# One first transfer for table and half a group, and four single chunks at the end

## The diff under test

The parameter table, the factors of a group of four chunks and the samples of two chunks become one first transfer into the head of the ring's buffer. The other two chunks of that group are zeros, written by GpSimd, so 23 full groups follow, and four single chunks stand at the end instead of two. VectorE and GpSimd write the zeros and ones of the start between them. ScalarE squares 5/8 of a group and VectorE 3/8, the row sums first. The squares of the last group go through `square_products` into the accumulator of the embedding between the products of single chunks 1 and 2; before, they went into `fin` as 32 matmuls of 128 columns in the tail. ScalarE squares the single chunks 1 and 2, VectorE the chunks 0 and 3; GpSimd squares none. `sums` is multiplied before the last quarter of the first layer.

```diff
-ROW = XW + GROUP * W
-
-FIRST = ROW // 2
+ROW = GW + XW
 RING = 4
 LAPS = 6
 
+
 GROUPS = LAPS * RING
-assert GROUPS * GROUP + 2 == CHUNKS
-ENDS = 2
-SQUARES = ((0, XW // 2), (XW // 2, XW))
+HEAD = 2
+ENDS = 4
+assert (GROUPS - 1) * GROUP + HEAD + ENDS == CHUNKS
+
+SHARE = XW * 5 // 8
...
+C_ALL = C_END + ENDS * W
+FIRST = C_ALL + GW + HEAD * B
...
+            sp.dma_start(xw[:, 0:FIRST], first).then_inc(loaded[0], 16)
+            for n in range(1, GROUPS):
                 if n >= RING:
                     sp.wait_ge(embedded, n - RING + 1)
                     sp.wait_ge(act_squared, n - RING + 2)
                     sp.wait_ge(dve_squared, n - RING + 2)
-                if n == 0:
-                    sp.dma_start(xw[:, 0, 0:FIRST], groups[0, :, 0:FIRST]).then_inc(first_loaded, 16)
-                    sp.dma_start(xw[:, 0, FIRST:ROW], groups[0, :, FIRST:ROW]).then_inc(loaded[0], 16)
-                    sp.dma_start(par[:, :], params).then_inc(par_loaded, 16)
-                else:
-                    sp.dma_start(xw[:, n % RING, :], groups[n]).then_inc(loaded[n % RING], 16)
+                sp.dma_start(slot_row(n % RING, 0, ROW), groups[n - 1]).then_inc(loaded[n % RING], 16)
...
         def _(pool):
-            nc.gpsimd.memset(pick[:, :], 0.0).then_inc(cleared, 1)
-            nc.gpsimd.memset(ones[:, :], 0.0).then_inc(cleared, 1)
-            nc.gpsimd.memset(zeros[:, :], 0.0).then_inc(inits_set, 1)
-            pool.wait_ge(cleared, 2)
-            nc.gpsimd.memset(pick[0:1, ONE_LIN:ONE + 1], 1.0).then_inc(inits_set, 1)
-            nc.gpsimd.memset(ones[0:1, :], 1.0).then_inc(inits_set, 1)
-            nc.gpsimd.memset(sq[:, RING - 1, 0:XW // 2], 0.0).then_inc(act_squared, 1)
-            nc.gpsimd.memset(sq[:, RING - 1, XW // 2:XW], 0.0).then_inc(dve_squared, 1)
+            nc.gpsimd.memset(samples(0, HEAD * B, XW), 0.0).then_inc(rest_zeroed, 1)
+            nc.gpsimd.memset(gz[:, EARLY, :], 0.0).then_inc(g_done, 1)
             nc.gpsimd.memset(gz[:, 0:EARLY, :], 0.0).then_inc(squares_used, EARLY)
-            nc.gpsimd.memset(gz[:, EARLY, :], 0.0).then_inc(g_done, 1)
-            pool.wait_ge(end_loaded[1], 16)
-            nc.gpsimd.tensor_tensor(sqe[:, 1, :], xe[:, 1, :], xe[:, 1, :], ALU.mult).then_inc(last_squared, 1)
+            nc.gpsimd.memset(sq[:, RING - 1, SHARE:XW], 0.0).then_inc(dve_squared, 1)
...
-            a, b = SQUARES[0]
-            act.wait_ge(first_loaded, 16)
+            act.wait_ge(rest_zeroed, 1)
+            act.wait_ge(act_squared, 1)
             with act.Fori(0, LAPS) as lap:
                 for r in range(RING):
                     act.wait_ge(loaded[r], (lap + 1) * 16)
                     act.wait_ge(squares_used, lap * RING + r + 1)
-                    nc.scalar.activation(sq[:, r, a:b], xw[:, r, a:b], ACT.Square).then_inc(act_squared, 1)
-            act.wait_ge(embedded, GROUPS + 2)
+                    nc.scalar.activation(sq[:, r, 0:SHARE], samples(r, 0, SHARE), ACT.Square).then_inc(act_squared, 1)
+
+            for t in (1, 2):
+                act.wait_ge(end_loaded[t], 16)
+                nc.scalar.activation(sqe[:, t, :], xe[:, t, :], ACT.Square).then_inc(end_squared, 1)
+            act.wait_ge(embedded, GROUPS + 1)
...
-            dve.wait_ge(par_loaded, 16)
-            end_factors = par[:, C_END:C_ALL].rearrange("p (c k) -> p c k", k=W)[:, :, 0:E]
-            factor_squares(fsqe[:, :, :], end_factors).then_inc(end_fsq, 1)
+            nc.vector.memset(zeros[:, :], 0.0).then_inc(inits_set, 1)
+            nc.vector.memset(pick[:, :], 0.0).then_inc(pick_cleared, 1)
+            nc.vector.memset(ones[:, :], 1.0).then_inc(inits_set, 1)
+            dve.wait_ge(pick_cleared, 1)
+            nc.vector.memset(pick[:, ONE_LIN:ONE + 1], 1.0).then_inc(inits_set, 1)
+            nc.vector.memset(sq[:, RING - 1, 0:SHARE], 0.0).then_inc(act_squared, 1)
+
+            dve.wait_ge(loaded[0], 16)
+            factor_squares(fsqe[:, :, :], factors(par[:, C_END:C_ALL])).then_inc(end_fsq, 1)
             dve.wait_ge(end_fsq, 1)
             nc.vector.tensor_reduce(ge[:, :], fsqe[:, :, :], AX_X, ALU.add).then_inc(end_g, 1)
 
-            dve.wait_ge(first_loaded, 16)
+            dve.wait_ge(rest_zeroed, 1)
             dve.wait_ge(g_done, 1)
-            a, b = SQUARES[1]
+            dve.wait_ge(dve_squared, 1)
             with dve.Fori(0, LAPS) as lap:
                 for r in range(RING):
                     dve.wait_ge(loaded[r], (lap + 1) * 16)
                     dve.wait_ge(squares_used, lap * RING + r + 1)
                     slot = fsq[:, r, :].rearrange("p (c k) -> p c k", k=E)
-                    factor_squares(slot, factors(r)).then_inc(fsq_done, 1)
-                    square(sq[:, r, a:b], xw[:, r, a:b])
+                    factor_squares(slot, factors(slot_row(r, 0, GW))).then_inc(fsq_done, 1)
                     dve.wait_ge(fsq_done, lap * RING + r + 1)
                     sums_at = gz[:, r, :].rearrange("p (c k) -> p c k", k=ROWS)[:, :, W]
                     nc.vector.tensor_reduce(sums_at, slot, AX_X, ALU.add).then_inc(g_done, 1)
+                    x = samples(r, SHARE, XW)
+                    nc.vector.tensor_tensor(sq[:, r, SHARE:XW], x, x, ALU.mult).then_inc(dve_squared, 1)
+
+            def scaled(out, a, t, b, op):
+                return nc.vector.scalar_tensor_tensor(out=out, in0=a, scalar=ge[:, t:t + 1], in1=b, op0=ALU.mult, op1=op)
+
             dve.wait_ge(end_loaded[0], 16)
             dve.wait_ge(end_g, 1)
-            nc.vector.scalar_tensor_tensor(out=sqe[:, 0, :], in0=xe[:, 0, :], scalar=ge[:, 0:1], in1=xe[:, 0, :],
-                                           op0=ALU.mult, op1=ALU.mult).then_inc(end_squared, 1)
-
+            scaled(part[:, 0, :], xe[:, 0, :], 0, xe[:, 0, :], ALU.mult).then_inc(part_done, 1)
+            dve.wait_ge(end_squared, 1)
+            dve.wait_ge(part_done, 1)
+            scaled(part[:, 1, :], sqe[:, 1, :], 1, part[:, 0, :], ALU.add).then_inc(ends_added, 1)
+            dve.wait_ge(end_loaded[3], 16)
+            scaled(sqe[:, 3, :], xe[:, 3, :], 3, xe[:, 3, :], ALU.mult).then_inc(last_squared, 1)
...
-            dve.wait_ge(end_squared, 1)
-            dve.wait_ge(last_squared, 1)
-            nc.vector.scalar_tensor_tensor(out=sqe[:, 2, :], in0=sqe[:, 1, :], scalar=ge[:, 1:2], in1=sqe[:, 0, :],
-                                           op0=ALU.mult, op1=ALU.add).then_inc(ends_added, 1)
...
+            def end_products(t):
+                pe.wait_ge(end_loaded[t], 16)
+                return by_quarters(emb, W, par[:, C_END + t * W:C_END + (t + 1) * W], xe[:, t, :])
...
-            pe.wait_ge(par_loaded, 16)
-            for t in range(ENDS):
-                pe.wait_ge(end_loaded[t], 16)
-                by_quarters(emb, W, par[:, C_END + t * W:C_END + (t + 1) * W], xe[:, t, :]).then_inc(embedded, 1)
-
-            def group_squares(c):
-                row_product(fin, lambda q: squares_weights(RING - 1, c)[:, W:ROWS],
-                            lambda q: sq[:, RING - 1, c * B + q * BLOCK:c * B + (q + 1) * BLOCK])
...
+            def first_layer(q):
+                pe.wait_ge(emb_copied[q], 1)
+                dense(h1[q], 0, C_W1, H1, emb_sb[:, quarter(q)]).then_inc(h1_done, 1)
+
+            def second_layer(q):
+                pe.wait_ge(h1_relu[q], 1)
+                dense(h2_bank[q // 2], q % 2 * H2, C_W2, H2, h1_sb[:, quarter(q)]).then_inc(h2_done, 1)
+
+            end_products(0)
+            end_products(1)
             pe.wait_ge(act_squared, GROUPS + 1)
             pe.wait_ge(dve_squared, GROUPS + 1)
             pe.wait_ge(g_done, GROUPS + 1)
-            group_squares(0)
-            group_squares(1)
+            square_products(RING - 1)
+            end_products(2)
+            end_products(3).then_inc(embedded, 1)
+
+
+            pe.wait_ge(ends_added, 1)
+            row_product(fin, lambda q: par[:, C_ONE:C_ONE + 1], quarters(part[:, 1, :]))
+            pe.wait_ge(end_g, 1)
+            pe.wait_ge(end_squared, 2)
+            row_product(fin, lambda q: ge[:, 2:3], quarters(sqe[:, 2, :]))
+            first_layer(0)
+            first_layer(1)
+            first_layer(2)
+            pe.wait_ge(emb_copied[3], 1)
+            row_product(sums, lambda q: par[:, C_SUMS:C_SUMS + 2], quarters(emb_sb), 2).then_inc(sums_done, 1)
+            first_layer(3)
             for q in range(TILES):
-                pe.wait_ge(emb_copied[q], 1)
-                dense(h1[q], 0, C_W1, H1, emb_sb[:, quarter(q)]).then_inc(h1_done, 1)
-            row_product(sums, lambda q: par[:, C_SUMS:C_SUMS + 2], quarters(emb_sb), 2).then_inc(sums_done, 1)
-            for q in range(TILES):
-                pe.wait_ge(h1_relu[q], 1)
-                dense(h2_bank[q // 2], q % 2 * H2, C_W2, H2, h1_sb[:, quarter(q)]).then_inc(h2_done, 1)
-            group_squares(2)
-            group_squares(3)
-            pe.wait_ge(ends_added, 1)
```

(114 more changed lines are left out.)

## The computation

```python
# input_data 512 x 12500 (f32), factors 12500 x 16, W1 128 x 16, W2 64 x 128, W3 1 x 64
x_reg = input_data @ W_lin.T + b_lin
emb = input_data @ factors
sum_squared = jnp.square(emb.sum(axis=1))
squared_sum = (jnp.square(input_data) @ jnp.square(factors)).sum(axis=1)
h = jax.nn.relu(emb @ W1.T + b1)
h = jax.nn.relu(h @ W2.T + b2)
dnn_out = h @ W3.T + b3
x = x_reg + 0.5 * (sum_squared - squared_sum)[:, None] + dnn_out
return (0.5 + jax.nn.sigmoid(x) * 5.0).squeeze()
```

## Where the time went without the edit

| | |
|---|---|
| time, median of 3 runs | 75.22 us (74.9 to 75.61) |
| profiled execution: its time, its span | 75.39 us, 73.6 us |
| busy share of the span: TensorE, VectorE, ScalarE, GpSimd | 72%, 54%, 40%, 7% |
| chain that ended last: DMA of the groups | 72% of the span |
| DMA read | 26.65 MB |
| the first 16 group-square matmuls into `fin`, behind the last chunk | 0.62 us |

### Its profile

How to read it: one execution, slowest core, us unless ns; L and a number is a source line. 1 busy time by engine, 2 the same in 40 slices (tenths; PEclk the granted TensorE clock), 3 DMA queues, 4 the chain that set the end, 5 groups by cost and what they waited for, 6 DMA issues and landing times.

```text
span 73.6 us, 1395 instructions
## 1 busy us (share of the span) xinstructions
PE 53.0 (72%) x515; PEld 11.2 (15%) x515; DVE 39.4 (54%) x81; ACT 29.1 (40%) x35; POOL 5.0 (7%) x14
## 2 busy tenths in 40 slices
PE   0439999667866966786697679669766966879950
PEld 0111111100101010011101001100100110015920
DVE  0004585467448546744854684476458447649920
ACT  6205055145325513531552354155235414526520
POOL 7940000000000000000000000000000000005000
PEclk9999999999999999999999999999999999999999
DMA  1899999999999999999999999999999999970000
GB/s 14 281 408 367 409 405 419 437 432 428 419 419 437 432 423 409 428 428 428 409 432 428 423 409 432 423 423 414 432 419 432 409 432 419 417 303 2 9 0 1
DMA packets 4041, 26.67 MB, mean 362 GB/s; under 512 B 452, under 2 KB 584, under 8 KB 1096
## 3 DMA queue, kind: packets, MB, share of 16 engines
q1 hardware_dynamic: 4040, 26.65, 87.9%
HBM read 26.65 MB, written 0.00 MB: 362 GB/s over the span
## 4 chain that ended last, share of the span: by engine, by line
DMA 72%; DVE 12%; PE 8%; SPq 2%; issue 2%; ACT 0%; DVEq 0%
DMA xw<-groups 72%; DVE sq L211 9%; PE emb L256 3%; PE fin L256 3%; DVE fsq L208 2%; PE h L315 2%; SPq L160 1%; SPq L158 1%; SPq L157 1%; SPq L156 1%; ACT sig L203 0%; PE emb L315 0%; DVEq L225 0%; DVE y L251 0%; PE sums L256 0%
## 5 line engine op out<-in xcount | busy, mean ns | idle before, releaser
L191 ACT ACTIVATE sq<-xw 128x1024 f32<-128x1024 f32 x24 | 25.4, 1060 | 39.1 <-DMA xw<-groups 39.1
L256 PE MATMUL emb<-sq,gz 128*18 128x512 f32 x192 | 26.6, 624 | 15.5 <-DVE gz L231 13.6
L211 DVE TENSOR_TENSOR sq<-xw 128x1024 f32<-128x1024 f32 x24 | 29.2, 1218 | 0.0
L256 PE MATMUL emb<-xw 128*17 128x512 f32 x192 | 26.2, 613 | 0.0
L208 DVE SCALAR_TENSOR_TENSOR fsq<-xw 128x64 f32<-128x64 f32 x24 | 5.4, 226 | 24.7 <-DMA xw<-groups 24.5
L256 PEld LDWEIGHTS emb<-sq,gz 128*18 128x18 f32 x192 | 4.0, 97 | 37.0 <-ACT sq L191 33.3
L256 PEld LDWEIGHTS emb<-xw 128*17 128x17 f32 x192 | 3.7, 98 | 18.1 <-DMA xw<-groups 17.2
L180 POOL TENSOR_TENSOR sqe<-xe 128x512 f32<-128x512 f32 x1 | 1.0, 1039 | 62.5 <-DMA xe<-ends 62.5
L231 DVE TENSOR_REDUCE gz<-fsq 128x4 f32<-128x64 f32 x24 | 5.1, 214 | 0.0
L208 DVE SCALAR_TENSOR_TENSOR fsqe<-par 128x32 f32<-128x32 f32 x1 | 0.2, 194 | 6.3 <-DMA par<-params 6.3
L259 PE MATMUL emb<-ones,pick 32*128 32x512 bf16 x1 | 0.6, 604 | 2.4 <-POOL ones L174 2.4
(11 more groups left out here) (39 smaller groups left out, 12.2 us busy)
## 6 DMA issues: line engine op xcount, KB each, us to landing
xw<-groups SPq DMA_DIRECT2D x23, 1058.0 KB, 8.7
xw<-groups SPq DMA_DIRECT2D x2, 529.0 KB, 4.2
xe<-ends SPq DMA_DIRECT2D x2, 256.0 KB, 9.1
par<-params SPq DMA_DIRECT2D x1, 119.0 KB, 4.6
out<-y SPq DMA_DIRECT2D x1, 2.0 KB
```

The source lines that it names most:

```text
L191: nc.scalar.activation(sq[:, r, a:b], xw[:, r, a:b], ACT.Square).then_inc(act_squared, 1)
L211: nc.vector.tensor_tensor(dst, src, src, ALU.mult).then_inc(dve_squared, 1)
L256: return nc.tensor.matmul(acc, weights, data, start=False, stop=True, skip_group_check=True)
```

## A guess before measuring

The prediction took the stream of the table to bound the kernel. From 75.22 us it subtracted 0.2 us for the stream's end and 0.35 us for the tail, giving about 74.65 us, range 74.0 to 75.2.

## Measured

Run time stayed within half a per cent, down by 0.38%.

The changed kernel takes 75.02 us (median of 20 runs, 74.7 to 75.29) against 75.27 us for the kernel before, timed in the same rounds. The ratio is 0.9962, with a 95% interval of 0.995 to 0.9975: faster by 0.19 to 0.38 us. The profiled execution has a span of 73.3 us (before: 73.6) and took 75.06 us.

A forecast was written before the change was run, and what follows sets the result against it.

The forecast's parts named there:

- an earlier end of the stream: Stream of the table: the last chunk's landing moves from 66.96 to about 66.75 us, worth 0.2 us.
- a shorter tail: Work after the last landing: fewer operations there, less later square products and an extra VectorE end square, 0.35 us net.
- The front: Start of the stream: parameters' small rows lose about 0.39 us; packing them into the first transfer returns about half, 0.2 us.
- The loop: Group loop: engines have slack, so the 5/8 split and order of squares cost nothing; 2.56 us a group.
- the end operation between the sums and `line`: Tail, VectorE: a 0.73 us addition holds `line` 0.4 us; the change does it before the layers.
- the later square products: Tail, TensorE: the last group's products between single chunks end the last chunk's product perhaps 0.15 us later after its landing.
- GpSimd out of the way: Tail: VectorE's first end square takes 1.42 us beside GpSimd's square, the same shape later 0.73; the change drops GpSimd's square.
- The feared case: Tail: three chained VectorE end operations at 1.42 us instead of 0.73 hold the ReLUs about 1 us; time about 75.7 us.

## Afterwards

### Why the prediction was right in direction and wrong in size

The prediction forecast 74.65 us, 0.2 us from an earlier end of the stream and 0.35 us from a shorter tail; the ratio of 0.9962 means 0.29 us in all. The direction and the range held, the size did not. The step that failed in the sum is the tail's 0.35 us, of which 0.09 came. The main cause of what was measured: one transfer in place of two halves and a table of small rows let the stream run 0.51 us ahead by group 1, the new places in the last work took 0.19 us off the time from the first copy of the accumulator to the sigmoid (less 0.10 us that the copy starts later after the last landing), and 0.26 us went back in the loop, because the table moved the ring to SBUF addresses at which a group takes 2.574 us instead of 2.562.

**The front: right in kind, too small.** The prediction took half of the 0.39 us that the stream lost while the parameters moved. The gain was 0.51 us beyond the bytes that only moved to the end. About 0.29 us of it were there by the end of the third microsecond, which the prediction did not look at: the second and third moved 71 and 322 KB instead of 38 and 233. What is left, about 0.2 us, is close to the term that was forecast. The 0.51 us are those of one execution; the start of group 1 varies by 0.28 us between profiles. That a separate transfer for the table can cost much was shown by sending the table by itself, in rows of 1088 bytes, right behind the samples: group 1 came 1.68 us later, the stream fell to 237 GB/s for a microsecond, and the kernel took 76.64 us. The loss came on the large rows of the groups behind the table, though, after the table had landed. The Trainium skill, page "DMA: Bandwidth & Descriptors", section "Specifications", gives 512 bytes as the smallest transfer for the full rate. The trace does not contradict it: from 3.5 to 4.0 us, while most of the rows of 1088 bytes moved, the rate was 415 GB/s, the same as in the changed kernel, so the loss is not in the rate of these rows. How the 0.51 us divide between the table and the second half-group transfer was not tried.

**The loop: a term put at nothing.** The prediction said that the loop's new split of squares costs nothing, and that was right: with halves and the old order put back a group still took 2.574 us. But it carried the old 2.56 us over without a reason, as if the transfers could not change. The table now lies at the head of the ring's buffer and pushes the four slots 1088 bytes up. The old kernel with this move alone (the tiles behind the ring went up with it) took 2.575 us a group and 75.55 us, a ratio of 1.0039 (1.0013 to 1.0064) to itself. 64 bytes more changed nothing, and neither did another order of the arrays in DRAM. The Trainium skill, page "DMA: Bandwidth & Descriptors", section "How a descriptor splits into AXI transactions", says that a transfer off a 256-byte boundary pays for the bytes below it. As an estimate from that, the 64 bytes that put the first slot on the boundary would have saved about 2% of each group; measured was no difference, so what makes one set of addresses slower is not this rule alone and stays open. The front's excess and the loop's loss cancel: the last single chunk landed 0.24 us earlier, close to the 0.2 us that was forecast for the stream. That this term came out is luck.

**The tail: the term that was mis-sized.** The prediction said that the end operation between the sums and `line` holds `line` up by 0.4 us, and that with it out of the way, and 16 matmuls fewer, 0.35 us would be saved net, with 0.15 us for the later square products taken off. Those products cost 0.10 us (0.62 us from the last landing to the first copy instead of 0.52), near the forecast. From the copy to the sigmoid 0.19 us were saved, so 0.09 us net. The prediction priced one chain and not the one beside it. The chain of `line` did get shorter: `s2` ended 2.84 us after the first copy before (67.41 to 70.25) and 2.23 us after (67.27 to 69.50). But the sum in `fin` also needs the layers. Before, TensorE began their products at 70.52 us, behind those of `s2`, while the last ReLU had ended at 70.15; in the changed kernel such products start 0.05 us after it. So the layers were about 0.32 us ahead, and with the layers as they were no shorter chain of `line` could save more than that. Afterwards the layers end last, and they got longer: their last ReLU ends 2.87 us after the first copy (67.27 to 70.14), before it was 2.74 us (67.41 to 70.15). 0.32 less 0.13 is the 0.19 us that was measured. The layers got longer because the change multiplies `sums` ahead of the last quarter of the first layer, which the prediction does not price. With `sums` alone put back behind the first layer, the last ReLU ended 2.65 us after the first copy, copy to sigmoid took 3.19 us instead of 3.39, and the kernel 74.67 us, a ratio of 0.9927 (0.9901 to 0.9953) to the kernel before, where the prediction had put the change itself. In its profile the tail is 0.20 us of the lead over the changed kernel's, and an earlier start, which varies between executions, the other 0.28. The upper end of that interval just meets the changed kernel's (0.995 to 0.9975), so the trace carries this reading more than the time does.

**GpSimd out of the way: right.** The feared case, three end operations of 1.42 us on VectorE, did not come. Each takes 0.75 us, where the first took 1.42 us beside GpSimd's square. The Trainium skill, page "SBUF — State Buffer", section "Who interferes with whom", says that a VectorE instruction with two SBUF inputs contends with a GpSimd instruction that reads SBUF; the trace agrees, 1.42 us with it and 0.75 us without.

### What to carry to other kernels

When a wait on the last chain is removed, find the chain that ends next and how far ahead of its use it is; here that was 0.32 us, and an instruction moved ahead for the first chain lengthened the second. In a kernel bound by its stream, compare the pace per tile before and after over many tiles: 12 ns a group are invisible in one, and over 22 groups they took back half of what the front gained. Try packing a small table into a large first transfer: here the kernel with the table as a second transfer took 76.64 us, and with it packed 75.02.

### What the runs showed of the hardware that was not expected

The SBUF addresses of a ring, or of the tiles that moved with it, change the pace of the same transfers by 0.5%: 2.562 us for 1.083 MB with the ring at its old place (one trace), 2.574 to 2.575 us with it 1088 or 1152 bytes further (seven traces), in the old program as in the new one, whatever the engines did. And with a transfer of 139 KB in rows of 1088 bytes, read 5456 bytes apart, sent by itself behind the first one, the next group came 1.68 us later, five times what the table's bytes take. The delay fell on the large rows behind the table, after it had landed; the DMA engines' busy share fell to 0.77 for a microsecond although three groups were queued. The reason is open.
